# Feed forward: the rounded upper halves of the gated blocks move from VectorE to ScalarE

**Trace summary.** The page is one execution under the profiler, slowest core; times in us unless marked ns, Lnnn a source line. Parts: engine busy times, 40 slices in busy tenths (PEclk is TensorE's granted clock), DMA queues, the critical chain, the costliest instruction groups (busy, mean ns, idle before and its releaser), DMA issues. The chain is left out here.

```text
span 2309.2 us, 41607 instructions
## 1 busy us (share of the span) xinstructions
PE 2001.2 (87%) x14076; PEld 1258.2 (54%) x14076; DVE 1693.7 (73%) x4335; ACT 1307.8 (57%) x2668; POOL 979.0 (42%) x879
## 2 busy tenths in 40 slices
PE   6958888876999999749999977989898799899886
PEld 3313333325777777337777735656565566556554
DVE  3639999965888888548888946686676866766766
ACT  4944344443666665314445445775777566857765
POOL 0349899823000000434445424454353544544534
PEclk9979999986999999869999998999999989999998
DMA  1023333212112110362220011101000011011000
GB/s 64 4 77 109 109 110 109 73 74 76 37 37 74 37 37 0 140 201 49 56 56 27 19 69 44 36 2 35 17 20 29 1 45 35 2 35 36 2 1 37
DMA packets 43761, 116.69 MB, mean 51 GB/s; under 512 B 4648, under 2 KB 13632, under 8 KB 41088
## 3 DMA queue, kind: packets, MB, share of 16 engines
q1 hardware_dynamic: 43552, 114.06, 16.3%
HBM read 82.71 MB, written 16.12 MB: 43 GB/s over the span
## 5 line engine op out<-in xcount | busy, mean ns | idle before, releaser
L517 POOL TENSOR_TENSOR ms_inp<-a_w,ms_Bb 128x1024 f32<-128x1024 f32 x128 | 296.0, 2344 | 30.4 <-DVE ms_st L545 19.6
L545 DVE TENSOR_TENSOR_SCAN ms_st<-ms_ring,ms_inp 128x1024 f32<-128x1024 f32 x128 | 286.6, 2279 | 21.1 <-POOL ms_inp L517 11.4
L581 PE MATMUL ms_p_y<-ms_st,k_consts 128*128 128x512 f32 x512 | 252.8, 619 | 52.3 <-DVE ms_st L545 52.3
L1732 ACT ACTIVATE at_sqq<-at_sqk,at_nb,at_rnq 128x128 f32<-128x128 f32 x512 | 247.6, 486 | 16.8 <-DVE at_nb L1839 14.9
L809 ACT ACTIVATE mo_hid<-mo_p_up,b_gw 128x512 f32<-128x512 f32 x256 | 170.0, 694 | 130.9 <-PE mo_p_up L93 130.4
L1798 DVE SCALAR_TENSOR_TENSOR at_oT<-at_bank,d_dv,d_tables 128x512 f32<-128x512 f32 x256 | 180.9, 747 | 82.4 <-ACT at_sqq L1692 43.3
L502 ACT ACTIVATE ms_ring<-a_delta 128x1024 f32<-128x1024 f32 x128 | 131.8, 1030 | 187.5 <-DVE ms_st L545 176.8
L1920 POOL TENSOR_TENSOR at_sqq<-at_sqq,at_rs 128x256 f32<-128x256 f32 x256 | 162.2, 648 | 154.1 <-DVE at_rs L1847 152.0
L1293 ACT ACTIVATE ba_pT<-ba_p_t 128x512 f32<-128x512 f32 x240 | 133.3, 597 | 163.5 <-PE ba_p_t L1177 161.6
L1144 POOL TENSOR_SCALAR_AFFINE_SELECT ba_pT<-ba_pT 128x512 f32<-128x512 f32 x224 | 138.4, 635 | 170.7 <-ACT ba_pT L1293 169.4
L581 PEld LDWEIGHTS ms_p_y<-ms_st,k_consts 128*128 128x128 f32 x512 | 89.0, 191 | 214.9 <-DVE ms_st L545 144.3
(11 more groups left out here) (259 smaller groups left out, 5125.3 us busy)
## 6 DMA issues: line engine op xcount, KB each, us to landing
ms_Bb<-B_scratch SPq DMA_DIRECT2D x16, 2048.0 KB
mo_wb<-w_scratch SPq DMA_DIRECT2D x8, 2048.0 KB
at_v_mid<-at_v SPq DMA_DIRECT2D x24, 512.0 KB, 4.4
qk_scratch<-rq_hi SPq DMA_DIRECT2D x32, 256.0 KB, 4.5
c_kst<-qk_scratch SPq DMA_DIRECT2D x16, 416.0 KB
c_qx<-qk_scratch SPq DMA_DIRECT2D x64, 104.0 KB
bw_w_full<-in_W SPq DMA_DIRECT2D x2, 2048.0 KB
qk_scratch<-rq_lo SPq DMA_DIRECT2D x16, 256.0 KB, 4.7
```

Source lines behind the costliest of these rows:

```text
L517: nc.gpsimd.tensor_tensor(inp[:, at % NI, :], w[:, c, b * L:(b + 1) * L], Bb[:, q % 2, i, :], ALU.mult).then_inc(inp_done, 1)
L545: nc.vector.tensor_tensor_scan(st[:, at % NT, :], ring[place(b, k) % ND][:, :], inp[:, at % NI, :], 0.0, ALU.mult, ALU.add).then_inc(st_do ...
L581: last = nc.tensor.matmul(p_y[:, c, a, :], ident, st[:, at % NT, a * TILE:(a + 1) * TILE], start=False, stop=n == NS - 1)
L1732: nc.scalar.activation(pr[:, H % RP, c, :], ms[:, H % 2, c, :], ACT.Exp, bias=nb[:, H % 2, c:c + 1], scale=rnq[:, i, 4 * hf + c:4 * hf + c ...
```

**Old kernel.**

| what | us |
|---|---|
| median of 3 runs | 2307.43 (2304.76 to 2310.21) |
| profiled execution's own time | 2310.93 |
| its span | 2309.2 |
| busy: TensorE / VectorE / ScalarE / GpSimd | 2001.2 / 1693.7 / 1307.8 / 979.0 |
| 2240 to 2280 us, busy of 40: TensorE / VectorE / ScalarE / GpSimd | 33.65 / 33.00 / 31.70 / 20.36 |
| VectorE's rounded copies of the gated blocks, 1775 to 1855 us, mean of one | 0.792 |
| the same, 2180 to 2300 us | 0.624 |

**Task.**

```python
def _layer(x, wqkv, qs, ksc, wo, lg, lb, w1, b1, w2, b2):
    ...
    o = local_attention(q, k, v)
    ...
    x = x + o @ wo
    h = shift_token(x)
    mu = h.mean(-1, keepdims=True)
    var = h.var(-1, keepdims=True)
    h = (h - mu) / jnp.sqrt(var + 1e-05) * lg + lb
    h = h @ w1 + b1
    a, g = jnp.split(h, 2, axis=-1)
    h = a * jax.nn.gelu(g, approximate=False)
    x = x + h @ w2 + b2
    return x
```

**Patch.** The rounded copy of each gated block is made by ScalarE (`ACT.Copy` to the float32r view) rather than by VectorE. In ScalarE's order the copy of block 0 stands behind the Gelu of block 1, that of block 1 behind the Gelu of block 2, and that of block 2 behind the logarithm and exponential of tile t+2. The waits go along with it: each copy waits for its gated block, and from tile 2 on for the down product that read the same buffer.

```diff
+                def upper_hidden(t, r):
+                    u = 3 * t + r
+                    act.wait_ge(hm_done, u + 1)
+                    if t >= 2:
+                        act.wait_ge(down_mm, u - 5)
+                    nc.scalar.activation(hm_hi[0:HW[r], t % 2, r, :].bitcast(F32R), hm[0:HW[r], r, :], ACT.Copy).then_inc(hhi_done, 1)
+
                 def gate_result(t):
...
                         nc.scalar.activation(gg[0:HW[r], u % 2, :], p_u[0:HW[r], 2 * (u % 2) + 1, :], ACT.Gelu,
                                              bias=W["b1"][0:HW[r], 3 + r:4 + r]).then_inc(gelu_done, 1)
+                        if r > 0:
+                            upper_hidden(t, r - 1)
                     if t + 2 < NT:
                         inverse_deviation(t + 2)
+                    upper_hidden(t, 2)
                     if t + 3 < NT:
                         square(t + 3)
...
                     nc.vector.scalar_tensor_tensor(out=hm[0:HW[r], r, :], in0=p_u[0:HW[r], 2 * (u % 2), :],
                                                    scalar=W["b1"][0:HW[r], r:r + 1], in1=gg[0:HW[r], u % 2, :],
                                                    op0=ALU.add, op1=ALU.mult).then_inc(hm_done, 1)
-                    dve.wait_ge(hm_done, u + 1)
-                    if t >= 2:
-                        dve.wait_ge(down_mm, u - 5)
-                    upper(nc.vector, hm_hi[0:HW[r], t % 2, r, :], hm[0:HW[r], r, :]).then_inc(hhi_done, 1)
```

**After the run.** The edit cost 0.54% of the run time.

The kernel became slower: 2320.49 us median of 4 runs (2317.25 to 2321.59) against 2306.1 us for the kernel before beside it, a ratio of 1.0054 with a 95% interval of 1.0038 to 1.0069. The difference of the medians is 14.4 us. The two profiled executions lie only 6.3 us apart in span (2309.2 and 2315.5 us), because that of the kernel before lies at the long end of its runs (2310.93 us), that of the kernel after at the short end (2317.25 us), and the parts outside the feed forwards took more time in the former; within the two feed forwards they differ by 12.3 us (the table behind the experiments).

The account below looks back on a forecast made before the run. The prediction took ScalarE to pace the second feed forward and the first's early tiles, VectorE the first's later ones. About +6.3 us (second) and +4.7 us (first) summed to +11 us: 2318 us, range 2313 to 2322.

Parts of the forecast that it names:

- ScalarE sets the pace of the second feed forward: Second feed forward: 9.70 us from first Gelu to first Gelu, ScalarE idling only once, 1.93 us before the third Gelu.
- The first copy is free: Second feed forward: the first copy waits for the first product and falls inside ScalarE's 1.93 us of idle time.
- The second and third copies cost 0.63 us each: Both stand behind the third Gelu, where ScalarE has no slack: +1.25 us per tile of the second feed forward.
- No extra table load: ScalarE: no extra table load expected, since the gating copies already run under either table.
- First feed forward +4.7 us: All tiles go to about 9.6 us: 3 x 1.25, +0.95, +0.4, +0.4, minus about 0.8 in the last two.
- Second feed forward +6.3 us: Tiles 0 to 4 add 6.3 us, tile 5 about 1.1; tiles 6, 7 and the tail give back 0.5 each.
- The last tiles give back about half a microsecond each: Second feed forward: tiles 6 and 7, paced by VectorE, and the tail give back 0.5 us each, a copy's time.
- VectorE's relief is mostly unused: First feed forward: with all tiles at about 9.6 us, VectorE's relief, up to 2.8 us in a late tile, goes mostly unused.
- The way by which the kernel was to end not slower: Shorter products and down results hide ScalarE's copies, last tiles quicker: about 2304 us; faster 0.03, within 0.2% 0.06.
- the sum of +11 us: Whole kernel: about +6.3 us in the second feed forward and about +4.7 us in the first, giving 2318 us.

**Why the prediction was right, and where it was off.**

The main cause of the loss is the length of ScalarE's chain in each tile, that is of what it does one after the other between one tile's third Gelu and the next tile's first. In the kernel before, ScalarE has no slack there, and the change puts two copies into it. Spare copies at the same places, into a buffer that nothing reads, with all real upper halves left on VectorE, cost 9.6 us (ratio 1.0038) of the change's 14.4 us (ratio 1.0054), and gave the same full-clock tile: 10.72 us against the change's 10.73 and 9.70 before. With blocks 1 and 2 alone moved, the kernel lost 15.9 us; with block 0 alone moved, nothing that can be measured (ratio 0.9997).

- ScalarE sets the pace of the second feed forward, and its only idle stretch is the 1.93 us before the third Gelu: held. The tile of the kernel after has its third Gelu at 3.20 us, as before, and, at full clock, ScalarE without a gap behind it.
- The first copy is free: held. With it alone moved the tile stays at 9.69 us and the kernel at its time.
- The second and third copies cost 0.63 us each, 1.25 us per tile: right in mechanism, too high in size. Each is 0.62 us long in the profile but adds 0.52 us, since neighbours on ScalarE overlap; a tile at full clock grew by 1.03 us. The forecast took the length of one instruction where the step from start to start was to be had: the exponential is shown as 0.63 us and the square follows 0.54 us behind its start. The Trainium skill, "ScalarE: Activation LUTs", section "What ACT_TABLE_LOAD costs", puts an activation with immediate scale and bias at 186 ns + 0.833 ns per element and the overlap of neighbours at about 93 ns; an estimate from that is 0.61 us and 0.52 us for 512 elements, and this trace agrees with 0.62 and 0.52.
- No extra table load: held. ScalarE's instructions rose by 48, the copies alone. The Trainium skill, "ScalarE: Activation LUTs", section "Table sets: the hidden batching unit", says that cheap functions such as copy sit in every set; the trace agrees.
- First feed forward +4.7 us, its late tiles at 9.6 us: the stage grew by 4.9 us, but in another way. The chain alone gives 9.38 us (three spare copies); the change's late tiles take 9.95. GpSimd's subtraction for block 2 now falls on VectorE's normalisation, whose multiply and add goes from 0.55 to 1.42 us and makes the next tile's first product 0.6 us late. The forecast did not see that a later copy moves GpSimd's work onto VectorE's. The cost of a copy, set too high, covered it, and that was luck.
- Second feed forward +6.3 us: it grew by 7.4 us. The terms of that sum (6.3 and 1.1, less half a microsecond each for tile 6, tile 7 and the tail) give 5.9 as they are written. With a copy at its measured price they would give less still, so more than one microsecond was missing, and the missed term that the trace shows is TensorE's clock. It was 1.00 in all 14 full tiles of both feed forwards before (a full tile runs from its first Gelu to the next tile's) and below 1.00 in 5 of them after (0.78 to 0.86). Tiles 2, 4 and 5 of the second feed forward take 11.30, 11.95 and 10.73 us, where the three spare copies give 10.72, 10.72 and 10.25 at full clock; those 2.3 us are ScalarE's waits for TensorE.
- The last tiles give back about half a microsecond each, since VectorE paces them: the amount was near, the reason was not. Tile 6 grew, from 6.63 to 7.89 us in the first feed forward and from 8.18 to 8.75 us in the second, at clocks of 0.78 and 0.80; behind the last tile's first Gelu 2.8 and 1.6 us came back, which leaves 1.5 and 1.0 us. In the second feed forward of the kernel before VectorE was busy for only 5.49 of tile 6's 8.18 us, so it did not pace that tile. And the end of the first one was as short with three spare copies and all of VectorE's own work (14.63 us) as with the change (14.38 us, against 17.13 before), so this is not VectorE's relief either. The mean clock of that end was 0.77 before, 0.88 with the change and 1.00 with the spare copies.
- VectorE's relief is mostly unused: held. With the change VectorE had 19.5 us less to do, and the kernel lost more than with the three spare copies, where VectorE kept all of its work. With block 0 alone moved the relief made two late tiles 0.5 us shorter. The way by which the kernel was to end not slower, VectorE's freed time hiding the added copies, did not come about.

So the sum of +11 us was 3 us short of 14.4. The two profiled executions hold 12.3 us of it in the two feed forwards; the rest is of the size by which single runs differ. What the change loses beyond the chain, 4.8 us by the medians, goes with the late upper halves, their collision with VectorE and the lower clock; the intervals of the two ratios overlap, so its size is rough. The single profiled executions place some of it: in the first feed forward tiles 2 to 5, at full clock in both kernels, are 1.9 us longer together than with the three spare copies, which is the collision; in the second one the three tiles at a lower clock are 2.3 us longer, where the spare copies lost 0.7 us in one such tile.

Lateness is a real cost, and it does not simply add to that of the chain. With blocks 0 and 1 moved and block 2 left on VectorE the kernel lost 13.6 us, where one spare copy in block 1's place costs 3.0 us: there most of the loss is not the chain's length. Block 2's copy on VectorE ran into the late subtraction (1.34 us), and the ends of both feed forwards grew by 1.9 and 1.8 us. How these 10.6 us divide, and why TensorE's clock fell in some tiles and not in others, stays open. With the inverse deviation put ahead of block 1's copy, which delays that copy and brings the inverse deviation forward, the kernel lost 17.3 us.

**What to carry to other kernels.**

Before moving work to an engine with the lower busy share, look at that engine inside one tile of the stage: 57% over the span can be 100% behind the last thing it waits for. In this kernel work placed ahead of its last wait was free, and work placed behind it cost its step from start to start in every tile. Then ask who waits for the moved result: a later operand makes its user start later, and that user may land on a third engine's work.

**What the runs showed of the hardware that was not expected.**

In these traces three kinds of VectorE operation between SBUF buffers are drawn long when they start while GpSimd subtracts, and they end a little after GpSimd is done: the multiply and add took 0.55 us alone and 1.42 us when a 1.29 us subtraction stood in its way, ending 0.29 us after it. With the inverse deviation moved forward a rounded copy of 512 elements went from 0.43 to 1.39 us in the same way, and the difference of two buffers from 0.69 us to a mean of 1.32 us in three tiles. The Trainium skill, "SBUF — State Buffer", section "SBUF: two separate sides", describes a pair of ports that VectorE and GpSimd hold by turns, for a whole instruction, so that the other one waits; this case's durations agree with it.

TensorE's granted clock fell in some tiles that hold the same matmuls and a longer wait. The third up product waits for block 0's gated product, hence for ScalarE's first Gelu. Before, TensorE idled 1.4 us there in every steady tile of the second feed forward, and its clock stayed at 2.4 GHz. The timeline of TensorE in the kernel after, the two tiles whose mean clock was 0.85 and 0.86:

```profile
2246.00 0.46 PE L93 MATMUL ff_p_u<-ff_fh_hi,ff_w_hi 128*85 128x512 f32 x1 [2.50 <-DVE ff_hm L2131]
...
2268.03 0.72 PE L93 MATMUL ff_p_u<-ff_fh_hi,ff_w_hi 128*85 128x512 f32 x1 [2.54 <-DVE ff_hm L2131]
```

It idled 2.50 and 2.54 us, and parts of both tiles ran at 1.2 GHz. Such a wait alone doesn't settle it: with three spare copies TensorE idled 2.42 or 2.43 us in three tiles of the second feed forward, and only one of them had a lower clock. With one spare copy it idled 1.9 us in its steady tiles, and none had. Nor is a lower clock in a feed forward new: behind the last tile's first Gelu the mean clock was 0.77 and 0.66 in the kernel before.
